# Graph layer: normalisation statistics in PSUM, four hT buffers in the first node stage, a first search batch of two rows

## What was changed

The mean and the reciprocal deviation lie in PSUM bank 5 and not in SBUF; bank 5 also takes the root product of odd chunks, so the first of these waits for all ten chunks of h. The first node stage has four hT buffers, two of them in the room of `tile_no`, which is written later. In that stage ScalarE copies hT of two chunks, then y and root of two chunks, then counts three rows, where it went chunk by chunk and counted two rows each. The first search batch of five rows is split into two and three.

```diff
--- before.py
+++ after.py
@@ -74,7 +74,7 @@
 SEARCH_COLS = NODE_TILES + 1
 
 
-ROW_BATCHES = ((0, 5, False), (5, 18, True), (18, 26, True), (26, 34, True), (34, 40, False))
+ROW_BATCHES = ((0, 2, False), (2, 5, False), (5, 18, True), (18, 26, True), (26, 34, True), (34, 40, False))
 EARLY_COLS = 40
 LATE_BATCHES = ((40, 47), (47, 49), (49, SEARCH_COLS))
 ROWS_UNDER = 28
@@ -150,6 +150,8 @@
         wide = search_space[:, 0:BLOCKS * NODE_TILES * P // 2].bitcast(bf16).rearrange(
             "p (q k e) -> p q k e", k=NODE_TILES, e=P)
         tile_no = sb("tile_no", [P, NODE_TILES, P], bf16)
+        hT_more = tile_no[0:D + 1, :, :].rearrange("p k e -> p (k e)").bitcast(fp32)[:, 0:2 * NODE_CHUNK * P].rearrange(
+            "p (s c) -> p s c", s=2)
         dst_sb = sb("dst_sb", [P, STEPS], i32)[:, :]
         warm = sb("warm", [P, 1])
         row_ids = sb("row_ids", [1, P], i32)
@@ -184,7 +186,7 @@
 
         hot_parts = y_and_h[:, :, :].rearrange("p a c -> p (a c)")[:, 0:BLOCKS * 3 * D].rearrange(
             "p (q c) -> p q c", q=BLOCKS)
-        stats = sb("stats", [P, 4, NODE_TILES])
+        stats = sb("stats", [P, 3, NODE_TILES])
         ident = sb("ident", [P, P])
         w_node_sb = sb("w_node_sb", [D + 1, 2, 2 * D])
         w_edge_sb = sb("w_edge_sb", [P, 2, GROUP * D])
@@ -219,6 +221,12 @@
             words = BLOCKS * P // 2
             return psum[:, 512 * HOT_TILE_BANK + half * words:512 * HOT_TILE_BANK + (half + 1) * words]
 
+        def hT_of(stage, n):
+
+            if stage == 0 and n % 4 > 1:
+                return hT_more[:, n % 2, :]
+            return hT[:, n % 2, :]
+
         def hT_ps(half):
             return psum[0:D, 3072 * half:3072 * half + NODE_CHUNK * P]
 
@@ -226,6 +234,7 @@
             bank = 2 + 2 * half + term
             return psum[:, 512 * bank:512 * bank + NODE_CHUNK * D]
 
+        norm_ps = psum[:, 512 * 5:512 * 5 + 2 * NODE_TILES].rearrange("p (s k) -> p s k", s=2)
         lastT_ps = psum[0:D, 3584:3584 + P]
         carry_ps = psum[:, 3584 + P:3584 + P + D]
 
@@ -490,7 +499,7 @@
                     ordered += 1
                     pool.wait_ge(rows_found, ordered)
                 else:
-                    scalar_before = SCALAR_FOUND.stop - SCALAR_FOUND.start if b else 0
+                    scalar_before = SCALAR_FOUND.stop - SCALAR_FOUND.start if first >= SCALAR_FOUND.stop else 0
                     pool.wait_ge(rows_counted, end - scalar_before)
                 pool.tensor_copy(row_i[:, cols], row_f[:, cols]).then_inc(rows_found, 1)
                 ordered += 1
@@ -661,9 +670,10 @@
                 def copy_hT(c):
                     n, half, first, size = chunks[c]
                     act.wait_ge(hT_ready, n + 1)
-                    if n > 1:
-                        act.wait_ge(root_ready, n - 1)
-                    nc.scalar.copy(hT[0:D, half, 0:size * P], hT_ps(half)[:, 0:size * P]).then_inc(hT_copied, 1)
+                    buffers = 2 if stage else 4
+                    if n >= buffers:
+                        act.wait_ge(root_ready, n - buffers + 1)
+                    nc.scalar.copy(hT_of(stage, n)[0:D, 0:size * P], hT_ps(half)[:, 0:size * P]).then_inc(hT_copied, 1)
 
                 def copy_y(c):
                     n, half, first, size = chunks[c]
@@ -693,12 +703,14 @@
                     more = found + FIND_BEFORE[4]
                     find_rows(found, more)
                     take_root(1)
-                    for c in range(last - 1):
-                        copy_y(c)
+                    for c in range(0, last - 1, 2):
                         copy_hT(c + 2)
-                        copy_root(c)
-                        find_rows(more, min(more + 2, SCALAR_FOUND.stop))
-                        more = min(more + 2, SCALAR_FOUND.stop)
+                        copy_hT(c + 3)
+                        for pair in (c, c + 1):
+                            copy_y(pair)
+                            copy_root(pair)
+                        find_rows(more, min(more + 3, SCALAR_FOUND.stop))
+                        more = min(more + 3, SCALAR_FOUND.stop)
                     copy_y(last - 1)
                     copy_y(last)
                     copy_root(last - 1)
@@ -786,8 +798,10 @@
             def per_tile(ap, n=NODE_TILES):
                 return ap.unsqueeze(2).to_broadcast((P, n, D))
 
-            mean, var, std, rstd = (stats[:, s, :] for s in range(4))
+            mean, rstd = norm_ps[:, 0, :], norm_ps[:, 1, :]
+            var, std = stats[:, 1, :], stats[:, 2, :]
             nc.vector.memset(hT[D:D + 1, :, :], 1.0).then_inc(ones_ready, 1)
+            nc.vector.memset(hT_more[D:D + 1, :, :], 1.0).then_inc(ones_ready, 1)
             link(nc.vector.memset(carryT[:, 0:1], 0.0))
             link(nc.vector.memset(zero_state[:, :], 0.0))
 
@@ -1056,7 +1070,7 @@
         @block.tensor
         def _(pe):
             pe.wait_ge(ident_ready, 1)
-            pe.wait_ge(ones_ready, 1)
+            pe.wait_ge(ones_ready, 2)
             pe.wait_ge(w_in, 16 * (4 + 2 * GROUP))
 
             def node_products(stage):
@@ -1081,10 +1095,12 @@
                     pe.wait_ge(hT_copied, n + 1)
                     if n > 1:
                         pe.wait_ge((y_copied, root_stored)[term], n - 1)
+                    elif (n, term) == (1, 1):
+                        pe.wait_ge(h_ready, NODES_DONE[0])
                     for k in range(size):
                         rows = slice(0, D + term)
                         last = nc.tensor.matmul(
-                            node_ps(half, term)[:, k * D:(k + 1) * D], hT[rows, half, k * P:(k + 1) * P],
+                            node_ps(half, term)[:, k * D:(k + 1) * D], hT_of(stage, n)[rows, k * P:(k + 1) * P],
                             w_node_sb[rows, stage, term * D:(term + 1) * D], start=True, stop=True)
                     last.then_inc((y_ready, root_ready)[term], 1)
```

## The program it belongs to

```python
def conv(X, src, dst, edge_attr, W_msg, W_edge, W_root, b):
    msg = X[src] @ W_msg + edge_attr @ W_edge
    agg = segment_max(msg, dst, num_segments=6250)
    agg = where(isneginf(agg), 0.0, agg)
    return agg + X @ W_root + b

h = maximum(layernorm(x), 0.0)          # x: 6250 x 96, no scale or shift
c1 = leaky_relu(conv(h, ..., W1_msg, W1_edge, W1_root, b1))
c2 = leaky_relu(conv(c1, ..., W2_msg, W2_edge, W2_root, b2))
return x + c2                            # 200000 edges sorted by dst, edge_attr: 200000 x 32
```

## The kernel as it stood

| | |
|---|---|
| median of 3 runs | 3551.48 us (3549.11 to 3553.25) |
| profiled execution | 3551.57 us, span 3549.7 us, granted clock 0.967 |
| busy share of the span | PE 94%, weight loads 74%, VectorE 87%, ScalarE 10%, GpSimd 75% |
| edge gathers (L524) | 2634, mean 948 ns, 818.4 us idle before them, of it issue 800.3 us |
| ScalarE per chunk in the first node stage | hT copy 0.69 us, y copy 0.56, cast 0.59, root copy 0.56 |
| ScalarE per searched row (L612) | one every 0.65 us |
| TensorE, products of a pair of chunks (40) | 5.14 and 4.60 us up to 41 us, 8.69 us from 44 us |
| first one-hot product (L1146) | at 80.91 us |
| last one-hot product of the first layer done | about 1712.7 us; last edge gather there ends at about 1722.1 us |

### Its profile

The page is one execution under the profiler, slowest core; times in us unless marked ns, Lnnn a source line. Parts: engine busy times, 40 slices in busy tenths (PEclk is TensorE's granted clock), DMA queues, the critical chain, the costliest instruction groups (busy, mean ns, idle before and its releaser), DMA issues. The chain is left out here.

```text
span 3549.7 us, 91566 instructions
## 1 busy us (share of the span) xinstructions
PE 3327.1 (94%) x24911; PEld 2637.9 (74%) x24911; DVE 3084.4 (87%) x5372; ACT 367.1 (10%) x803; POOL 2655.9 (75%) x2812
## 2 busy tenths in 40 slices
PE   5999999999999999999599999999999999999990
PEld 5777777777777777777487777777777777777770
DVE  7999999998898988989669988898898998898982
ACT  7200000000000000000220000000000000000000
POOL 7777777777777777777767777777777777777775
PEclk7999999999999999999679999999999999999995
DMA  6334443334343333333323434333343333333333
GB/s 198 99 105 123 117 119 109 115 109 115 109 115 110 114 110 114 112 112 113 113 80 110 115 110 115 111 113 112 112 112 112 112 112 112 112 112 112 112 113 105
DMA packets 193879, 402.51 MB, mean 113 GB/s; under 512 B 83583, under 2 KB 89407, under 8 KB 193567
## 3 DMA queue, kind: packets, MB, share of 16 engines
q0 software_dynamic: 90752, 146.13, 19.8%
q1 hardware_dynamic: 96158, 254.38, 19.6%
q10 hardware_dynamic: 6912, 1.34, 0.2%
HBM read 240.14 MB, written 161.46 MB: 113 GB/s over the span
## 5 line engine op out<-in xcount | busy, mean ns | idle before, releaser
L524 POOL DMA_INDIRECT ring<-y_table,meta_sb x2634 | 2496.3, 948 | 818.4 <-issue 800.3
L1146 PE MATMUL psum<-y_parts,search_space 128*128 128x288 bf16 x21952 | 2767.6, 286 | 7.7 <-DVE search_space L870 7.7
L1146 PEld LDWEIGHTS psum<-y_parts,search_space 128*128 128x128 bf16 x21952 | 2156.5, 99 | 529.8 <-DVE search_space L870 7.9
L870 DVE TENSOR_TENSOR search_space<-psum,tile_no 128x6272 bf16<-128x6272 bf16 x448 | 1530.0, 3416 | 4.8 <-ACT tile_no L762 4.8
L972 DVE SCALAR_TENSOR_TENSOR ring<-ring,cut 128x96 f32<-128x96 f32 x3135 | 990.0, 316 | 62.1 <-DVE ring L972 0.5
L947 DVE TENSOR_TENSOR ring<-ring,psum 128x288 f32<-128x288 f32 (+1 forms) x784 | 386.3, 493 | 244.0 <-DMA ring<-y_table,meta_sb 208.0
L1133 PE MATMUL psum<-w_edge_sb,ea 128*128 128x288 f32 (+1 forms) x1568 | 508.9, 441 | 1.8 <-ACT root_sb L685 1.8
L738 ACT COPY y_and_h<-psum 128x288 f32<-128x288 f32 x448 | 178.5, 398 | 2560.9 <-PE psum L1146 1489.6
L1133 PEld LDWEIGHTS psum<-w_edge_sb,ea 128*128 128x128 f32 x1568 | 267.9, 190 | 101.8 <-issue 2.2
L1142 PEld LDWEIGHTS psum<-w_edge_sb,ea 128*128 128x128 f32 x896 | 167.8, 190 | 108.7 <-ACT y_and_h L738 65.2
L954 DVE TENSOR_REDUCE ring<-y_and_h 128x96 f32<-128x288 f32 x448 | 213.4, 476 | 33.4 <-ACT y_and_h L738 33.4
(11 more groups left out here) (87 smaller groups left out, 306.2 us busy)
## 6 DMA issues: line engine op xcount, KB each, us to landing
maxima<-ring SPq DMA_DIRECT2D x112, 960.0 KB, 3.9
ring<-y_table ACTq DMA_DIRECT2D x3456, 0.4 KB
ring<-y_table SPq DMA_DIRECT2D x3456, 0.4 KB
ea<-ea_t SPq DMA_DIRECT2D x114, 448.0 KB
maxima<-ring SPq DMA_DIRECT2D x112, 384.0 KB, 2.7
ring<-y_table,meta_sb POOLq DMA_INDIRECT x2634
hot_sb<-hot_src SPq DMA_DIRECT2D x114, 256.0 KB
y_table<-y_and_h SPq DMA_DIRECT2D x18, 240.0 KB, 2.8
```

Of the source, the lines that this page charges most:

```text
L524: pool.indirect_dma_start(out=ring_step(slot, j), out_offset=None, in_=y_table[:, :], in_offset=bass.IndirectOffsetOnAxis(ap=meta_sb[:, ha ...
L870: nc.vector.tensor_tensor(wide[:, q, :, :], hot_ids(half).bitcast(bf16)[:, q * P:(q + 1) * P].unsqueeze(1).to_broadcast((P, NODE_TILES, P) ...
L1146: last = nc.tensor.matmul(hot_bank(half, q), wide[:, q, k, :], y_parts[:, k, :, :].rearrange("p s d -> p (s d)"), start=False, stop=k == N ...
```

## A guess before measuring

The prediction took GpSimd to bound the kernel around the change: the first edge gather starts near 68.5 us, 71.92 - 68.5 = 3.4 us gained, of which PSUM operations may take 0.1. It forecast 3548.2 us, range 3544.8 to 3551.2.

## Timing with the edit

About level: a run takes 0.14% less time than it did.

| | before | changed |
|---|---|---|
| median of 22 executions each | 3548.11 us | 3544.97 us |
| lowest to highest | 3545.64 to 3555.17 | 3543.26 to 3547.30 |
| profiled execution | 3551.57, span 3549.7, clock 0.967 | 3544.89, span 3543.1, clock 0.970 |
| first edge gather | 71.92 us | 66.24 us |
| last edge gather of the first layer starts | 1721.20 us | 1715.24 us |

The ratio of the changed kernel to the one before is 0.9986 [0.9981, 0.9992]: 0.14% faster, within 0.2%, but the interval excludes 1. The two profiles lie 6.7 us apart and the medians 3.1 us; the experiments show why.

The account below looks back on a forecast made before the run.

Parts of the forecast that it names:

- its sum for the end of the search: GpSimd's search in the first node stage: ends again near 68.2 to 68.5 us, so the first edge gather starts near 68.5.
- GpSimd bounds the edge stage, and the start passes through one to one: First edge stage: gathers run back to back, waiting almost only for issue; it ends as much earlier as its first gather starts.
- The search's early gain is lost again at the eight-row batch, which needs 29 signs: GpSimd's search: gathers start about 2 us earlier, but the eight-row batch then waits for ScalarE's last sign, after the third pair.
- The 29th sign comes near 49 us: ScalarE, first node stage: from the root at 29.5, two pairs of 6.9 us, then 1.4 + 3.4 + 0.8 us, ending near 49.
- The rest of the search takes as long as before: GpSimd, from the eight-row batch on: after waiting for ScalarE until near 49, the search ends again near 68.2 to 68.5 us.
- The last store is off the path, whether the clock falls or not: Store of y_table: lands near 68 us at 1.2 GHz, about when the search ends, or near 61 at 2.4 GHz.
- Longer small operations on PSUM, 0.1 us: Small operations with PSUM operands: slightly longer, which may take 0.1 us of the gain.
- the forecast 3.4 us: Start of the first edge gather: near 68.5 us instead of 71.92, a gain of 3.4 us.
- The forecast of no change beyond 0.2%: Whole kernel: within 0.2% with chance 0.88, faster by over 0.2% with 0.08, slower by over 0.2% with 0.04.

## Review

### Why the prediction was right in its mechanism and wrong in its size

The main cause of the measured 0.14% is that GpSimd's first edge gather starts earlier: at 66.24 us in the changed kernel's profile, at 71.92 in the profile of before. From there to the end of the first layer's gathers the two run alike, 1649.28 us before (1721.20 - 71.92) and 1649.00 after, so the lead arrives whole. Counting one searched row earlier in the changed kernel, and nothing else, brought the start to 62.80 us and the median from 3544.97 to 3540.71 us; so this start, and the search before it, set the time.

The step of the prediction that failed is its sum for the end of the search: it put the first edge gather near 68.5 us, and it started at 66.24. With the 1.0 us that was gained behind that start, the changed kernel came 3.2 us under the forecast time (3544.97 against 3548.2 us), at the low edge of the stated range of 3544.8 to 3551.2.

- **GpSimd bounds the edge stage, and the start passes through one to one.** Right in the main. The lead was 5.68 us at the first gather, 5.96 at the last of the layer, 6.69 at the first gather of the second layer and 6.7 at the end. The last 0.7 us arose between the layers, where nothing was changed; which alignment of the engines gave them was not followed up.

- **The search's early gain is lost again at the eight-row batch, which needs 29 signs.** Right as a mechanism. (A sign is the result of counting one searched row.) With the statistics in PSUM and the smaller first batch GpSimd's first search gather started at 7.42 us and not at 9.76, it ran ahead from there, and then it waited 5.98 us for ScalarE. The change put the last of those signs behind the third pair of chunks; with it moved behind the second pair, the wait was 1.09 us.

- **The 29th sign comes near 49 us.** This term was mis-sized. It came at 47.5, and the eight-row batch began at 47.60, 1.4 us earlier than summed. The prediction added durations for a pair of chunks: 1.4 us for two hT copies, 3.4 for y, cast and root twice, 2.1 for three rows. On ScalarE an instruction often starts before its neighbour ends (a cast at 38.06 for 0.59 us, the next copy at 38.56), so the second pair, from its first copy to that of the third (36.32 to 42.52), took 1.15 + 3.08 + 1.97 = 6.20 us where 6.9 was added up.

- **The rest of the search takes as long as before.** This term was mis-sized too. The forecast kept the end of the search at 68.2 to 68.5. From the start of the eight-row batch to the end of the search the kernel before took 68.20 - 48.67 = 19.53 us, the changed one 65.94 - 47.60 = 18.34. Both make fourteen gathers there. Before, four of them took 1.07 to 1.33 us where most took 0.95, and each of the four had been issued while VectorE was in the middle of an operation with two SBUF operands; in the changed kernel no gather after 47.60 was, and the longest took 1.00. The two terms make 1.4 + 1.2 = 2.6 us, which is 49 + 19.53 + 0.30 = 68.8 less 66.24; the forecast had rounded its sum to 68.5.

- **The last store is off the path, whether the clock falls or not.** The first half was right: the last store of y was issued at 56.5 us, and the gather at 66.24 waited for nothing but its issue. The second half was never put to the test: in the profile of the changed kernel the clock stayed up until that store, and all 22 executions had a mean clock of 0.970 or 0.971.

- **Longer small operations on PSUM, 0.1 us.** Too small to matter: the reciprocal took 0.31 us with its result in PSUM and 0.30 before.

- **Not in the prediction: the profile of before was one in which the clock fell.** The forecast subtracted 3.4 us from 3551.48, the median of three executions. Over 31 later executions the kernel before had twelve with a median of 3552.1 us and a mean clock of 0.967 or less, and nineteen with a median of 3547.3 and 0.968 or more. The two that were profiled belong to the twelve, and in both the clock fell to 1.2 GHz near 43.5 us, in the middle of the first node stage. That the nineteen kept it there is inferred: no profile of this kernel shows it. With the statistics and the small first batch alone one profile shows the clock held and one shows it lost. The changed kernel gains 7.1 us on the twelve (3552.1 - 3544.97) and 2.3 us on the nineteen. Against the median of before in the first comparison, 3548.11, that is 3.1 us. So it was luck that the difference came out near the forecast 3.4 us, by two errors against each other: the start moved by 5.68 us where 3.4 was forecast, and the baseline was 3.4 us above the median of 22 executions.

- **The forecast of no change beyond 0.2%.** The time did end within 0.2%, but the interval of the ratio, 0.9981 to 0.9992, excludes no change: the kernel is faster, by a little.

The parts alone: with only the hT part the kernel took 3547.2 us and its search bounded it (start 67.79); with only the statistics and the two-row batch it took 3541.6 us in an execution where the clock held and 3550.7 us in one where it fell. So the statistics and the batch make the search shorter, and the hT part makes the node stage short in every execution; but it delays the 29th sign, and where the clock would have held anyway that costs more than the earlier store saves (first edge gather at 66.24 us with it, at 63.34 without). In the three kernels that have the hT part all executions kept a mean clock of 0.970 or 0.971; with the statistics and the batch alone four of ten did, at 3540.48 to 3541.80 us, and the other six took 3545.79 to 3553.59. One row counted earlier gets back what the new order lost: 3540.71 us in the median, 3539.75 to 3542.94.

### What to carry to other kernels

When two chains meet at one start, here the search and the store of y, look at what each waits for after the change and not only at the one that ended last before. A reordering that speeds one chain can move the last of a handful of small producers behind a bigger block of work; count which position of the loop delivers the value that the other engine waits for. And before subtracting from a profile, compare its time and its mean clock with those of other executions of the same kernel.

### What the runs showed of the hardware

The same program can lose TensorE's clock in one execution and keep it in another. With the statistics and the batch alone, the clock in the windows was 0.50 throughout 44 to 54 us in one execution and 1.00 in the other; times were 3550.71 and 3541.59 us. Before the fall near 43.5 us in the kernel before, TensorE had been idle from 41.7 to 43.3 us; before the fall near 35.9 in the other kernel it had been idle for about 0.7 us. With the hT copies two by two (the changed kernel) it was busy from 34 to 54 us and the clock stayed up. That idle stretches bring it down is not shown. The kernel before was idle just as long at 34.4 to 36.0 us, and its clock held then; in the execution that kept its clock, TensorE was idle from 41.2 to 42.8 us. The windows show it: length, busy us (instructions) of TensorE, weight loads, VectorE, ScalarE, GpSimd, then the clock. The first three are of the kernel before, the last of the execution that kept its clock.

```profile
35.00:36.00 1.00, 0.02 (x1) 0.05 (x2) 1.00 (x3) 1.00 (x3) 0.69 (x2) 1.00 0.85 294
42.00:43.00 1.00, 0.00 (x0) 0.00 (x0) 0.38 (x1) 1.00 (x2) 0.70 (x2) 1.00 0.78 217
43.00:44.00 1.00, 0.74 (x5) 0.76 (x6) 0.97 (x2) 1.00 (x3) 0.69 (x2) 0.75 0.93 246
...
41.00:44.00 3.00, 1.43 (x14) 1.23 (x12) 2.50 (x6) 2.75 (x7) 1.09 (x2) 1.00 0.88 267
```

Filling the idle stretch at 41.7 us with more products, in the kernel before, gave a held clock in the profile and one mean clock of 0.967 among ten, against 12 of 31 at 0.967 or less without; but four more of the ten had 0.968 or 0.969. The Trainium skill, page "TensorE: Matmul & The Clock Gate", section "What's actually happening", says of the rise of the clock at a kernel's start that the engine's activity is watched independently of that start, so that the same kernel changes clock at different points from run to run. The two executions agree with that as far as they differ although the kernel is the same; what they show is a fall, in one of them.

An indirect gather on GpSimd that was issued in the middle of a VectorE operation with two SBUF operands waited for its end. The timeline of the kernel before shows it during the subtraction of the mean (L810) and again, for a shorter operation, in the split of y (L852):

```profile
12.22 2.66 DVE L810 TENSOR_TENSOR root_sb<-ring,stats 128x2400 f32<-128x2400 f32 x1
12.49 3.21 POOL L499 DMA_INDIRECT search_space<-dst_rows,row_i  x1 [0.30 <-issue]
...
51.99 0.66 DVE L852 TENSOR_TENSOR rest<-y_and_h,y_parts 128x480 f32<-128x480 f32 x1 [0.91 <-ACT y_parts L676]
52.19 1.28 POOL L499 DMA_INDIRECT search_space<-dst_rows,row_i  x1 [0.30 <-issue]
```

With the mean in PSUM, the first pair in the changed kernel:

```profile
12.00 2.65 DVE L824 TENSOR_TENSOR root_sb<-ring,psum 128x2400 f32<-128x2400 f32 x1
...
12.83 0.95 POOL L508 DMA_INDIRECT search_space<-dst_rows,row_i  x1 [0.30 <-issue]
```

VectorE's operation takes as long with the operand in PSUM (2.65 against 2.66 us), and the gather issued inside it takes 0.95 us and not 3.21. The Trainium skill, page "SBUF — State Buffer", section "Who interferes with whom", says that a VectorE instruction with two SBUF inputs contends with a GpSimd instruction that reads SBUF (the gather takes its indices, `row_i`, from there), and that the order of issue decides which of the two blocks. The trace agrees: the stretched gather ends at 12.49 + 3.21 = 15.70 us, so an undisturbed one of 0.95 us would have begun at 14.75, and VectorE's operation ends at 14.88. The gather at 52.19 and that at 66.87 also ended 0.82 us after the operation that they met. One that was issued only 0.02 us after such an operation began, at 33.37 us in the kernel before, was not held up: it took 0.95 us.
